# Attention: one order of logits and maxima across tiles, and a loop of two tiles in place of six

### What does this kernel compute?

```python
h = _rmsnorm(x, norm_w)
v = (h @ W_v.T).reshape(B, T, H, M)
gate_logits = (h @ W_a.T).reshape(B, T, H, M, M + 1)
gates = jax.nn.softmax(gate_logits, axis=-1)
a0 = gates[..., 0]
A = gates[..., 1:]
...
def step(state, inp):
    At, ut = inp
    new = jnp.einsum('bhij,bhj->bhi', At, state) + ut
    return (new, new)
_, ys = jax.lax.scan(step, init, (A_t, u_t))
h_out = jnp.moveaxis(ys, 0, 1).reshape(B, T, D)
return x + h_out @ W_out.T
```

### Which lines change?

The order of PE's work is the same for each pair, also across tile borders: the logits of a pair, then the subtraction of the pair two before and the maxima of the pair one before, wherever these belong to the last tile. Three pairs in a row share no slot, except at the pairs 13 and 15 of each 16, whose slot is that of the pair two before; there PE subtracts and turns the maxima first. With this pattern the slots repeat after two tiles, and the loop body holds two: six tiles ahead of the loop, 24 in twelve passes, two after it.

```diff
 ROWS_OF_PAIR = 2 * M
+
+
+SLOT = [(p + 1) % 3 for p in range(13)] + [0, 2, 0]
 
 def attention(nc, g, a):
     with ExitStack() as ctx:
@@ -1059,17 +1062,23 @@
 
         def iterations(eng, body):
 
-            for it in range(LAG_A):
-                body(it, it // 2, it % 2, turn_of(it))
-            with eng.Fori(0, (TILES - 2 * LAG_A) // 6) as q:
-                for u in range(LAG_A, LAG_A + 6):
-                    body(6 * q + u, 3 * q + u // 2, u % 2, turn_of(u))
-            for it in range(TILES - LAG_A, TILES + LAG_A):
-                body(it, it // 2, it % 2, turn_of(it))
-
-        def turn_of(it):
-
-            return PAIRS_OF_HEADS * it % 3
+            for it in range(LAG_A + 2):
+                body(it, it // 2, it % 2)
+            with eng.Fori(LAG_A // 2 + 1, TILES // 2 - 1) as q:
+                body(2 * q, q, 0)
+                body(2 * q + 1, q, 1)
+            for it in range(TILES - 2, TILES + LAG_A):
+                body(it, it // 2, it % 2)
+
+        def slot(par, j):
+
+            return SLOT[(PAIRS_OF_HEADS * par + j) % (2 * PAIRS_OF_HEADS)]
+
+        def last_user(par, j):
+
+            p = PAIRS_OF_HEADS * par + j
+            ago = next(d for d in range(1, 2 * PAIRS_OF_HEADS) if SLOT[p - d] == SLOT[p])
+            return (0, j - ago) if j >= ago else (1, j - ago + PAIRS_OF_HEADS)
 
         def on(it, lag):
 
@@ -1098,7 +1107,7 @@
                              g.g_dram[kpar][4 * j:4 * j + 4].rearrange("h (b t) c -> (h b) (t c)", b=BATCH)
                              ).then_inc(g_in[kpar], 16)
 
-            def body(it, q, par, rot):
+            def body(it, q, par):
                 kpar = 1 - par
                 kept_now = count(it - 2)
                 written = count(16 * (it - LAG_O) + 16)
@@ -1148,18 +1157,20 @@
                         i += 1
                 return last
 
-            def slot_free(it, j):
-
-                if not (early(it, 1) and j < 3):
-                    pe.wait_ge(ex_ok, PAIRS_OF_HEADS * it + j - 2)
-                if j == 2 and on(it, LAG_A):
-                    pe.wait_ge(ot_full, it - LAG_A + 1)
-                if j == 4:
-                    pe.wait_ge(v_sb, it + 1)
-                if j == 5 and ahead(it):
-                    pe.wait_ge(ht_full, it + 2)
-                if j == 7 and on(it, LAG_A):
-                    pe.wait_ge(o_sb, it - LAG_A + 1)
+            def slot_free(it, par, j):
+
+                back, i = last_user(par, j)
+                if early(it, back):
+                    return
+                pe.wait_ge(ex_ok, PAIRS_OF_HEADS * (it - back) + i + 1)
+                if i == 1:
+                    pe.wait_ge(v_sb, it - back + 1)
+                if i == 2 and ahead(it - back):
+                    pe.wait_ge(ht_full, it - back + 2)
+                if i == 4 and on(it - back, LAG_A):
+                    pe.wait_ge(o_sb, it - back - LAG_A + 1)
+                if i == 7 and on(it - back, LAG_O):
+                    pe.wait_ge(ot_full, it - back - LAG_O + 1)
 
             def logits(par, j, r):
                 for s in range(2):
@@ -1183,7 +1194,7 @@
 
             pe.wait_ge(ident_b_ok, 1)
             pe.wait_ge(spread_ok, 1)
-            h_transpose(0, 0, 2)
+            h_transpose(0, 0, slot(1, 7))
 
             def values(par, r):
                 for c in range(KD):
@@ -1202,17 +1213,32 @@
                     last = product(beside[r][:, c], ot, [x[:, :, c * P:(c + 1) * P] for x in wo])
                 last.then_inc(o_ok, 1)
 
-            def body(it, q, par, rot):
+            def maxima_off(it, par, j):
+
+                if j < 2 and on(it, 1):
+                    subtract(it - 1, PAIRS_OF_HEADS - 2 + j, slot(1 - par, PAIRS_OF_HEADS - 2 + j))
+                if j >= 2 and on(it, 0):
+                    subtract(it, j - 2, slot(par, j - 2))
+                if j == 0 and on(it, 1):
+                    turn_maxima(it - 1, PAIRS_OF_HEADS - 1, slot(1 - par, PAIRS_OF_HEADS - 1))
+                if j >= 1 and on(it, 0):
+                    turn_maxima(it, j - 1, slot(par, j - 1))
+
+            def body(it, q, par):
                 for j in range(PAIRS_OF_HEADS):
+                    r = slot(par, j)
+                    soon = j >= 2 and slot(par, j - 2) == r
+                    if soon:
+                        maxima_off(it, par, j)
                     if on(it, 0):
-                        slot_free(it, j)
+                        slot_free(it, par, j)
                     elif j == 4:
                         pe.wait_ge(ex_ok, PAIRS_OF_HEADS * TILES)
+                        pe.wait_ge(ot_full, it - LAG_A + 1)
                     elif j == 7 and on(it, LAG_O):
                         pe.wait_ge(o_sb, it - LAG_A + 1)
                     if j == 0 and on(it, 0):
                         pe.wait_ge(ht_lo, it + 1)
-                    r = (rot + j) % 3
                     if j == 1 and on(it, 0):
                         values(par, r)
                     if j == 2 and on(it, 0) and ahead(it):
...
@@ -1223,16 +1249,8 @@
                         out_transpose(it, r)
                     if on(it, 0):
                         logits(par, j, r)
-                    if j == 0 and on(it, 1):
-                        subtract(it - 1, PAIRS_OF_HEADS - 1, (rot + 2) % 3)
-                    if on(it, 0):
-                        if j >= 2:
-                            subtract(it, j - 2, (r + 1) % 3)
-                        if j >= 1:
-                            turn_maxima(it, j - 1, (r + 2) % 3)
-                if on(it, 0):
-                    subtract(it, PAIRS_OF_HEADS - 2, (rot + PAIRS_OF_HEADS - 2) % 3)
-                    turn_maxima(it, PAIRS_OF_HEADS - 1, (rot + PAIRS_OF_HEADS - 1) % 3)
+                    if not soon:
+                        maxima_off(it, par, j)
 
             iterations(pe, body)
 
...
@@ -1307,30 +1325,29 @@
                     act.wait_ge(x_add, k)
                 act.activation(halves(out_rows), beside[r], ACT.Copy, scale=1.0 / WS).then_inc(o_sb, 1)
 
-            def body(it, q, par, rot):
-                if on(it, 1):
-                    exponential(it - 1, 1 - par, PAIRS_OF_HEADS - 1, q - (1 if par == 0 else 0), (rot + 2) % 3)
-                if on(it, LAG_A):
-                    out_columns(it - LAG_A, (rot + 2) % 3)
+            def body(it, q, par):
                 for j in range(PAIRS_OF_HEADS):
-                    r = (rot + j - 2) % 3
-                    if on(it, 0):
-                        if j >= 2:
-                            exponential(it, par, j - 2, q, r)
-                        if j >= 1:
-                            copy_maxima(it, j - 1, (r + 1) % 3)
-                        if j == 3:
-                            values(it, par, r)
-                        if j == 4 and ahead(it):
-                            h_columns(it + 1, 1 - par, r)
-                        if j == 5 and (not isinstance(it, int) or it + 2 < TILES):
-                            h_row(it + 2, par)
-                            x_self(it + 2)
+                    i = (j - 2) % PAIRS_OF_HEADS
+                    r = slot(1 - par if j < 2 else par, i)
+                    if j < 2 and on(it, 1):
+                        exponential(it - 1, 1 - par, i, q - (1 if par == 0 else 0), r)
+                    if j == 1 and on(it, LAG_A):
+                        out_columns(it - LAG_A, r)
+                    if j >= 2 and on(it, 0):
+                        exponential(it, par, i, q, r)
+                    if j == 0 and on(it, 1):
+                        copy_maxima(it - 1, PAIRS_OF_HEADS - 1, slot(1 - par, PAIRS_OF_HEADS - 1))
+                    if j >= 1 and on(it, 0):
+                        copy_maxima(it, j - 1, slot(par, j - 1))
+                    if j == 3 and on(it, 0):
+                        values(it, par, r)
+                    if j == 4 and on(it, 0) and ahead(it):
+                        h_columns(it + 1, 1 - par, r)
+                    if j == 5 and (not isinstance(it, int) or it + 2 < TILES):
+                        h_row(it + 2, par)
+                        x_self(it + 2)
                     if j == 6 and on(it, LAG_A):
                         output(it - LAG_A, r)
-                if on(it, 0):
-                    exponential(it, par, PAIRS_OF_HEADS - 2, q, (rot + PAIRS_OF_HEADS - 2) % 3)
-                    copy_maxima(it, PAIRS_OF_HEADS - 1, (rot + PAIRS_OF_HEADS - 1) % 3)
 
             iterations(act, body)
 
```

More of the change, by code:

```diff
@@ L1274, in _ @@
                 x_self(k)
-            h_columns(0, 0, 2)
+            h_columns(0, 0, slot(1, 7))
             def exponential(it, par, j, uses, r):
@@ L1432, in _, with maximum @@
             dve.engine_nop().then_inc(scales_ok, 1)
-            def maximum(it, h, rot):
+            def maximum(it, par, h):
                 j = h // 2
-                r = (rot + j) % 3
+                r = slot(par, j)
                 if h % 2 == 0:
@@ L1476, in other_work @@
```

(2 more changed lines are left out.)

### What did one profiled run look like?

The page is one execution under the profiler, slowest core; times in us unless marked ns, Lnnn a source line. Parts: engine busy times, 40 slices in busy tenths (PEclk is TensorE's granted clock), DMA queues, the critical chain, the costliest instruction groups (busy, mean ns, idle before and its releaser), DMA issues. The chain is left out here.

```text
span 2133.0 us, 46957 instructions
## 1 busy us (share of the span) xinstructions
PE 1623.1 (76%) x14384; PEld 1293.6 (61%) x14385; DVE 1462.8 (69%) x4210; ACT 822.2 (39%) x1551; POOL 910.7 (43%) x1290
## 2 busy tenths in 40 slices
PE   0376799999993577777777777777258799999983
PEld 0365689999972344545544544555137699999973
DVE  0658654454568389989989989999956654544565
ACT  0455544444432333333333333333153244444431
POOL 0027622222137466656656656666300722222165
PEclk9998899999995799999999999999658999999997
DMA  9320223222325288787877877878506012122135
GB/s 159 126 80 1 62 72 99 89 97 90 99 85 175 69 212 208 202 205 182 206 200 182 207 195 184 210 192 218 141 11 251 21 60 64 59 66 61 50 91 152
DMA packets 214243, 273.74 MB, mean 128 GB/s; under 512 B 78289, under 2 KB 193745, under 8 KB 209745
## 3 DMA queue, kind: packets, MB, share of 16 engines
q1 hardware_dynamic: 200336, 234.65, 41.4%
q0 software_dynamic: 13760, 37.26, 6.4%
HBM read 149.70 MB, written 122.16 MB: 127 GB/s over the span
## 5 line engine op out<-in xcount | busy, mean ns | idle before, releaser
L444 PE MATMUL psum<-work,expert_weights 128*128 128x256 f16 x5280 | 629.4, 277 | 27.7 <-DVE work L828 25.5
L444 PEld LDWEIGHTS psum<-work,expert_weights 128*128 (+1 forms) x5280 | 523.6, 100 | 100.9 <-DVE work L828 12.7
L1147 PE MATMUL psum<-gate_weights,work 128*128 128x272 f16 (+1 forms) x3840 | 459.7, 274 | 125.1 <-ACT expert_weights L1282 53.0
L1147 PEld LDWEIGHTS psum<-gate_weights,work 128*128 128x128 f16 x3840 | 339.8, 101 | 205.5 <-ACT expert_weights L1282 116.0
L940 POOL DMA_INDIRECT work<-token_rows,tokens_of_slots x156 | 147.6, 946 | 467.4 <-PE psum L370 440.6
L1282 ACT ACTIVATE expert_weights<-psum 128x544 f32<-128x544 f32 x256 | 159.6, 623 | 452.4 <-PE psum L1180 452.4
L459 PE MATMUL psum<-expert_weights,work 128*128 (+1 forms) x2640 | 327.2, 274 | 8.4 <-DVE work L834 8.3
L826 DVE SCALAR_TENSOR_TENSOR work<-work,psum 128x512 f32<-128x512 f32 x220 | 150.9, 686 | 265.4 <-ACT work L625 265.2
L459 PEld LDWEIGHTS psum<-expert_weights,work 128*128 128x128 f16 x2640 | 254.9, 98 | 38.4 <-issue 7.7
L632 ACT ACTIVATE work<-work 128x512 f16<-128x512 f32 x220 | 138.5, 630 | 351.0 <-DVE work L828 351.0
L834 DVE TENSOR_TENSOR work<-work 128x512 f16<-128x512 f32 x220 | 158.4, 720 | 165.7 <-ACT work L632 165.7
(11 more groups left out here) (155 smaller groups left out, 1505.6 us busy)
## 6 DMA issues: line engine op xcount, KB each, us to landing
gates<-expert_weights SPq DMA_DIRECT2D x128, 576.0 KB, 5.0
expert_weights<-gates SPq DMA_DIRECT2D x128, 576.0 KB, 7.6
slot_outputs<-gate_weights SPq DMA_DIRECT2D x78, 256.0 KB, 2.1
expert_weights<-in_w SPq DMA_DIRECT2D x18, 512.0 KB, 10.7
split_weights<-expert_weights SPq DMA_DIRECT2D x18, 512.0 KB, 2.9
expert_weights<-split_weights SPq DMA_DIRECT2D x1, 9216.0 KB, 37.2
token_rows<-gate_weights SPq DMA_DIRECT2D x2, 4096.0 KB, 14.6
expert_weights<-in_W_a SPq DMA_DIRECT2D x17, 256.0 KB, 4.1
```

Of the source, the lines that this page charges most:

```text
L444: last = pe.matmul(ps[:, h, c * ITEM:(c + 1) * ITEM], g.wf[:, bass.ds(wbase + off, P)], xt[par][:, lx, k], start=(i == 0), stop=(i == 5))
L1147: last = pe.matmul(out, left[:, l, k], right[r][:, k], start=(i == 0), stop=(i == 5))
```

### What were the times without the change?

| | before |
|---|---|
| time, median of 3 (us) | 2128.51 (2126.39 to 2136.09) |
| the profiled execution: time, span (us) | 2135.1, 2133.0 |
| busy in the stretch 1335 to 1360 us of 25 us, within the attention loop (us) | DVE 23.91, PE 19.12, POOL 16.04, ACT 9.23 |
| the same from 935 to 960 us, across a jump back (us) | DVE 19.24, PE 16.42, POOL 12.63, ACT 8.02 |
| idle time of DVE ahead of the maxima (L1439), from 560 to 1600 us, waiting for the logits (us) | 66.3 in 63 waits, longest 6.7 |
| from one store of head outputs (L1112, one per tile) to the next (us) | 24.23 from 904.00 to 928.23; 24.10 from 1316.92 to 1341.02 |

### What happened to the run time?

Slower: a run takes 1.8% more time than it did.

The changed kernel takes 2167.65 us (median of 4 runs, 2165.44 to 2169.93), the kernel before 2129.5 us beside it (also 4 runs): ratio 1.0175, 95% interval 1.0147 to 1.0203. It is slower by 1.75%. The profiled execution has a span of 2163.7 us, before 2133.0.

A forecast was written before the change was run, and what follows sets the result against it. DVE was taken to set the pace in the attention loop. From 2128.5 us, less 23 for the loop and 3 for order and slots together, the forecast was 2102 us, range 2088 to 2132.

The forecast's parts named there:

- What bounds the kernel: Attention loop: DVE sets the pace, at 24.2 us per tile between jumps, idle only around the first pair of heads.
- The loop: Attention loop's jumps back: three cost 24.3 us, exit 1.5 more; eleven new ones 3 us in all; gain some 23 us.
- The new order and the reused slots: Tile borders and pairs 13 and 15 of each two tiles: saved waits less longer waits, counted as 3 us gain.
- The first half: Tile border, DVE's wait for the first logits: saves at most 0.5 us in each of about 28 tiles.
- The second half: Pairs 13 and 15: PE waits for a longer chain before these logits, with little slack; no size of its own.
- The strongest way to a slower end: Loop jumps cost 8.1 us whatever the body's length: adds 63 us, ending at 2192 us; any slower end 0.12.
- only PE's stall stayed: Loop jumps: only PE's stall remains, at some 4 us each, time near 2145 us; no chance of its own.

### Why was the prediction wrong?

The main cause of the slower kernel: PE's logits come too late for DVE, which sets the pace in most of the attention loop. Two things hold them back. At the pairs 13 and 15 of each 16 a PSUM slot is reused after two pairs, with the maxima of the pair between turned ahead of the logits; and at the tile border the subtraction of the last pairs comes only after the next tile's logits. DVE's wait for the logits rose from 66.3 to 107.6 us. Put in one after the other, the new order cost 23 us, the new slots with the early turning 32 us more, and the loop of two tiles gave 18 back; together 37 us of 2131.

**What bounds the kernel: right.** In the attention loop DVE paced before, with a wait of 0.4 us in a tile of 24.2. An added load of 1.5 us per tile on DVE (32 tiles, 48 us) made that kernel 48 us slower. The match is not exact, as DVE's waits grew too and the mean granted clock fell from 0.97 to 0.92.

**The loop, forecast to bring 23 us: right, and a little high.** With the changed kernel put back to a body of six tiles, 18 to 21 us were lost, and 9.9 us of DVE idle time with no releaser but "issue" came back at its three jumps. In the changed kernel this is 0.2 us. The Trainium skill, "Runtime: NRT & Kernel Launch", section "Instruction fetch mechanics", says that a taken branch out of the fetched window waits for a DMA fetch of its target, and that instructions come in blocks of 16 KiB. The trace agrees: the packets of one instruction queue have 0.75 MB / 46 = 16 KB, and from 850 to 1410 us the kernel before moved 69 packets on the two instruction queues, the changed one 7 from 850 to 1480 us.

**The new order and the reused slots, forecast to bring 3 us together: the step that failed.** The sum counted up to 0.5 us saved in each of 28 tiles, 14 us, and so left at most 11 us for the longer waits at the reused slots. With both, in a body of six tiles like the one before, the kernel took 2188.3 us: not 3 us less but 55 us more. Both halves of the step missed.

**The first half, the new order at the border, forecast to save: wrong in sign, where it is put alone.** This step looked at DVE's wait at the border and not at what the old order gave PE. The subtraction of the last but one pair ahead of the border had let PE make its next logits with fewer waits for exponentials. With the new order alone put into the kernel before, PE waits for exponentials ahead of logits 10 times in two tiles in place of 6, and 1.3 us per tile for the copy of the outputs; a tile took 25.4 us in place of 24.2, and the kernel 2155.8 us. The same load of 1.5 us per tile on DVE cost this kernel only 3 us: PE paced. Together with the new slots it is otherwise: with the old order put back into the changed kernel the time was 2192.4 us, 22 us more. There PE waits for DVE at pair 13 too (1.15 us), and the mean granted clock from 900 to 1480 us is 0.91, in the changed kernel 0.97.

**The second half, the reused slots, left at most 11 us: 32 us in fact, with the order in place.** The chain (maxima, transpose, copy, subtraction, exponential) was named, and its slack was called little, but it was never summed. In the trace of the changed kernel DVE stands 0.93 us for the logits of pair 13 and 0.97 us for those of pair 15 where the clock doesn't fall. Turning the maxima of pair 14 first makes PE wait 1.86 us, with 0.44 us of output transposes and 1.5 us of logits still to come before DVE can go on. With the maxima turned after the logits the changed kernel took 2152.3 us, 15 to 20 less; PE still waited 0.71 us for a copy and 0.71 us for an exponential there. The early turning costs without any early reuse too: put into the kernel before, it made that 53 us slower.

**What was not thought of: TensorE's clock.** In two of three rounds of two tiles the granted clock of the changed kernel halves around PE's wait at pair 15, and DVE's wait grows from 0.97 to some 2.5 us; two tiles then take up to 53.5 us in place of 51.0. Six tiles take 157.0 us, three rounds without a fall would take 152.9, and six tiles away from the jumps took 145.4 before. So an estimate from these times gives the clock some 4 us of 11.6. No run here takes the clock's fall away alone, so its share is read from the trace and not shown by an experiment.

**The strongest way to a slower end** was put in the jumps (2192 us, and 2145 if only PE's stall stayed). The time came out slower, but not by this: the eleven jumps cost nothing that the trace shows. The way that came true, a chain through a reused slot, stood in the prediction only inside the gain of 3 us, with no price of its own.

**Not settled:** how the costs of order and slots share out in the changed kernel. They don't add: the order costs 23 us in the old slots, and saves 22 us in the new ones.

### What carries over to other kernels?

Before one position of a ring of buffers is made shorter, sum the chain that frees it, engine by engine, against the time from the last use to the next, and put nothing ahead of the producer that the reuse doesn't demand. A wait of the pacing engine at a border may be what gives the other engine its lead: ask what the old order let the producer do early. When a change brings several things, such as a shorter loop body and the slot pattern it needs, price each against the other; here the body was worth some 20 us, and the order and pattern that it needed cost 55.

### What was not expected of the hardware?

- A jump back over a body of six tiles cost 8.1 us, and one over two tiles nothing that can be seen, though PE's part of the short body still has some 590 records.
- Less work on DVE did not make it faster: a small reciprocal (0.24 us) between dependent operations was free, and 16 of them as one instruction took 1.75 us, once in each of 32 tiles; the whole kernel became 48 us slower.
- After the same wait of PE (1.86 us), ahead of the same logits, the granted clock had halved in some rounds of the changed kernel and not in others: it was 0.57 from 1004 to 1012 us, 1.00 from 1110 to 1114 us.
